# A second cross-attention in one kernel: split products for queries and outputs, a regrouped order of fills, and exponentials taken head by head

**Profiler page.** One profiled execution on the slowest core, in us unless ns is written; L12 is line 12 of the kernel. 1 busy time (PEld: TensorE's weight loads), 2 busy tenths in 40 slices (PEclk: granted clock), 3 DMA queues, 4 the chain that ended last, 5 costly groups with the idle time before them and its releaser, 6 DMA issues. The chain is left out here.

```text
span 3913.7 us, 63024 instructions
## 1 busy us (share of the span) xinstructions
PE 3687.4 (94%) x22012; PEld 2948.3 (75%) x22012; DVE 2914.7 (74%) x4556; ACT 1886.7 (48%) x2672; POOL 1103.2 (28%) x1045
## 2 busy tenths in 40 slices
PE   7899999999889999999979999859999999999998
PEld 4556666666478889889965555559999999999998
DVE  5577766676668788787737887477888888888885
ACT  2555555565445555554425454214444444444443
POOL 2222211222001111111005665233334434433331
PEclk9999999999899999999989999869999999999999
DMA  4000001000248787786641231137777767776774
GB/s 164 29 32 14 30 33 35 32 8 22 81 163 277 244 283 250 258 279 207 205 145 52 76 97 55 43 99 219 229 234 237 237 211 237 235 238 208 237 238 129
DMA packets 387284, 597.36 MB, mean 153 GB/s; under 512 B 26592, under 2 KB 192544, under 8 KB 386849
## 3 DMA queue, kind: packets, MB, share of 16 engines
q1 hardware_dynamic: 352865, 522.21, 39.9%
q0 software_dynamic: 24864, 58.54, 6.9%
q10 hardware_dynamic: 9368, 14.33, 1.0%
HBM read 535.88 MB, written 59.12 MB: 152 GB/s over the span
## 5 line engine op out<-in xcount | busy, mean ns | idle before, releaser
L1550 PE MATMUL bank<-e_xh,e_WH 128*128 128x256 f32 x1984 | 563.5, 284 | 10.3 <-DVE e_xl L1417 10.3
L1386 DVE TENSOR_TENSOR e_all<-e_all_raw,e_WH 128x2048 fp32r<-128x2048 f32 x240 | 545.5, 2290 | 35.7 <-ACT e_WH L1380 35.5
L1550 PE MATMUL bank<-e_xl,e_WH 128*128 128x256 f32 x1984 | 562.4, 283 | 0.0
L1550 PE MATMUL bank<-e_xh,e_all 128*128 128x256 f32 x1984 | 562.4, 283 | 0.0
L1380 ACT ACTIVATE e_WH<-e_all_raw 128x2048 fp32r<-128x2048 f32 x240 | 458.1, 1910 | 153.2 <-DMA e_all_raw<-in_w 152.9
L1603 PE MATMUL bank<-e_WH,e_hh 128*128 128x512 f32 x1192 | 473.6, 397 | 0.0
L1603 PE MATMUL bank<-e_WH,e_hl 128*128 128x512 f32 x1192 | 468.4, 393 | 0.0
L1550 PEld LDWEIGHTS bank<-e_xh,e_WH 128*128 128x128 f32 x1984 | 379.3, 191 | 15.5 <-issue 10.9
L1550 PEld LDWEIGHTS bank<-e_xl,e_WH 128*128 128x128 f32 x1984 | 379.3, 191 | 0.9
L1550 PEld LDWEIGHTS bank<-e_xh,e_all 128*128 128x128 f32 x1984 | 379.3, 191 | 0.0
L1627 ACT ACTIVATE e_sil<-bank 128x256 f32<-128x256 f32 x248 | 95.3, 384 | 374.6 <-PE bank L1550 360.0
(11 more groups left out here) (390 smaller groups left out, 9309.7 us busy)
## 6 DMA issues: line engine op xcount, KB each, us to landing
e_all_raw<-in_w SPq DMA_DIRECT2D x320, 512.0 KB, 4.6
f_wl_raw<-in_w SPq DMA_DIRECT2D x120, 1024.0 KB, 5.9
e_all_raw<-in_w SPq DMA_DIRECT2D x80, 1024.0 KB, 5.4
e_rest_raw<-in_w SPq DMA_DIRECT2D x72, 1024.0 KB, 5.5
f_X<-in_x SPq DMA_DIRECT2D x32, 256.0 KB, 2.7
f_R<-in_x SPq DMA_DIRECT2D x32, 256.0 KB, 4.3
x<-f_R SPq DMA_DIRECT2D x32, 256.0 KB, 2.0
a_X<-x SPq DMA_DIRECT2D x32, 256.0 KB, 4.9
```

The costliest lines, as they stand in the source:

```text
L1386: dve.tensor_tensor(self.WL(p), self.raw(p), self.WH(p).bitcast(F32), ALU.subtract).then_inc(self.w_ready.sem, 1)
L1550: mm = nc.tensor.matmul(up[n % RING][:, q * ROWS:q * ROWS + ROWS], w, xx[:, c, :], start=(c == 0 and i == 0), stop=(c == DC - 1 and i == 2))
```

**Starting point.**

| what | value |
|---|---|
| median of three runs | 3909.21 us (3907.58 to 3912.58) |
| profiled execution: its own time, its span | 3915.45 us, 3913.7 us |
| TensorE matmul busy over the span | 3687.4 us (94%) |
| VectorE, ScalarE, GpSimd busy over the span | 2914.7 us (74%), 1886.7 us (48%), 1103.2 us (28%) |
| scores of the second attention: first and last start | 2055.3 us, 2486.9 us |

**Reference program.**

```python
def _L1_xattn_ref(x, y, wq, bq, wk, bk, wv, bv, wo, bo):
    q = (x @ wq + bq).reshape(B, SQ, N_HEADS, D_HEAD)
    k = (y @ wk + bk).reshape(B, SKV, N_HEADS, D_HEAD)
    v = (y @ wv + bv).reshape(B, SKV, N_HEADS, D_HEAD)
    scores = jnp.einsum('bqhd,bkhd->bhqk', q, k) / jnp.sqrt(jnp.asarray(D_HEAD, x.dtype))
    attn = jax.nn.softmax(scores, axis=-1)
    out = jnp.einsum('bhqk,bkhd->bqhd', attn, v).reshape(B, SQ, D_EMBED)
    return out @ wo + bo
...
x = x + jnp.tanh(g_xattn[0]) * _L0_xattn_ref(ctx_768, _layernorm(x, axis=-1), ...)
x = x + jnp.tanh(g_ffn[0]) * _L0_ffn_ref(_layernorm(x, axis=-1), ...)
x = x + jnp.tanh(g_xattn[1]) * _L1_xattn_ref(_layernorm(x, axis=-1), ctx_768, ...)
x = x + jnp.tanh(g_ffn[1]) * _L1_ffn_ref(_layernorm(x, axis=-1), ...)
```

**Patch.** Products. The query and output products take three float32r products for one float32 product: high by high, high by low, low by high. The weights are rounded and their low parts computed once at the start of the stage (ScalarE, then VectorE). The transposed input and the attention output are written as a high and a low part by two operations each; VectorE does both for "yt" and for two of four "pv", and the low part alone for the other two, whose high part ScalarE writes.

Softmax. VectorE finds the negated greatest score; ScalarE reads the scores from PSUM and takes one exponential per head, with the greatest as bias and the sum accumulated: 8 instructions a step in place of one. The subtraction and the sum on VectorE go. The scale moves into the query. The scores' banks are given back after the exponential, before it was after the subtraction. GpSimd's product with the inverse sums is issued one step later in its order.

Order. Each step has one q or o fill. The values are loaded batch by batch into three buffers.

```diff
-FILLS1 = ((("q", 2), ("r", 1), ("nt", 3)),
-          (("q", 3), ("yt", 0), ("r", 2)),
-          (("pv", 2), ("yt", 1), ("pv", 3), ("yt", 2), ("r", 3)),
-          (("yt", 3), ("o", 0), ("q", 0)),
-          (("o", 1),),
-          (("o", 2), ("nt", 0)),
-          (("o", 3), ("nt", 1)),
-          (("q", 1), ("pv", 0), ("pv", 1), ("r", 0), ("nt", 2)))
+FILLS1 = ((("q", 2), ("r", 3)),
+          (("q", 3), ("pv", 2)),
+          (("pv", 3), ("yt", 0), ("o", 0)),
+          (("o", 1), ("yt", 1)),
+          (("o", 2), ("yt", 2), ("nt", 0)),
+          (("o", 3), ("yt", 3), ("r", 0), ("nt", 1)),
+          (("q", 0), ("pv", 0), ("r", 1), ("nt", 2)),
+          (("q", 1), ("pv", 1), ("r", 2), ("nt", 3)))
...
+VALUES_DVE = (("pv", 0), ("pv", 1))
+KEYS_AT = 3
...
             def _(pe):
...
                     if u >= 2:
-                        pe.wait_ge(centred, u - 1)
+                        pe.wait_ge(exp_done, u - 1)
...
                         for c in range(DC):
-                            mm = nc.tensor.matmul(m, wq[:, c, a * P:a * P + P], xT[:, c, :], start=(c == 0), stop=(c == DC - 1))
+                            for j, (w, x) in enumerate(((wq_h, xh), (wq_h, xl), (wq_l, xh))):
+                                mm = nc.tensor.matmul(m, w[:, c, a * P:a * P + P], x[:, c, :], start=(c == 0 and j == 0),
+                                                      stop=(c == DC - 1 and j == 2))
...
                         for c in range(DC):
-                            mm = nc.tensor.matmul(m, OT[:, c, a * P:a * P + P], wo[:, c, :], start=(c == 0), stop=(c == DC - 1))
+                            for j, (o, w) in enumerate(((OTh, wo_h), (OTh, wo_l), (OTl, wo_h))):
+                                mm = nc.tensor.matmul(m, o[:, c, a * P:a * P + P], w[:, c, :], start=(c == 0 and j == 0),
+                                                      stop=(c == DC - 1 and j == 2))
...
             def _(act):
...
                 def exp(u):
-                    act.wait_ge(centred, u + 1)
-                    act.activation(Pr[:, u % 3, :, :, :], Pr[:, u % 3, :, :, :], ACT.Exp, scale=DH1 ** -0.5).then_inc(exp_done, 1)
+                    act.wait_ge(max_done, u + 1)
+                    if u >= 3:
+                        act.wait_ge(turned[1], u - 2)
+                    for h in range(2):
+                        for g in range(4):
+                            col = slice(4 * h + g, 4 * h + g + 1)
+                            e = act.activation(Pr[:, u % 3, h, g, :], Sb[u % 2][:, h, g, :], ACT.Exp, bias=nmax[:, u % 3, col],
+                                               accum_out=ssum[:, u % 3, col])
+                    e.then_inc(exp_done, 1)
...
                     elif kind == "pv":
 
-                        x = act.activation(OT[:, a, :], m, ACT.Identity, bias=bv[:, a:a + 1])
+                        act.activation(OTh[:, a, :], m, ACT.Identity, bias=bv[:, a:a + 1]).then_inc(o_high[1], 1)
+                        return
...
                         if u is not None:
                             keep_turned(u, 0)
-                        short = rest[0][0] in ("pv", "yt")
+                        short = rest[0][0] == "pv"
                         if short:
-                            empty(n, rest.pop(0))
-                        if s == BEFORE_EXP:
-
-                            if u is not None:
-                                keep_turned(u, 1)
                             empty(n, rest.pop(0))
                         if softmax(n):
                             exp(STEPS1 * n + s)
                         if not short:
                             empty(n, rest.pop(0))
-                        if u is not None and s != BEFORE_EXP:
+                        if u is not None:
                             keep_turned(u, 1)
...
             def _(dve):
...
-                def centre(u):
-                    flat8 = smax[:, u % 3, :].rearrange("p (h g) -> p h g", h=2)
+                def greatest(u):
                     dve.wait_ge(s_done, u + 1)
-                    dve.tensor_reduce(flat8, Sb[u % 2], AX.X, ALU.max).then_inc(max_done, 1)
-                    dve.wait_ge(max_done, u + 1)
-                    if u >= 3:
-                        dve.wait_ge(turned[1], u - 2)
-                    dve.tensor_tensor(Pr[:, u % 3, :, :, :], Sb[u % 2], flat8.unsqueeze(3).to_broadcast([P, 2, 4, CL]), ALU.subtract)\
-                        .then_inc(centred, 1)
-
-                def total(u):
+                    dve.tensor_reduce(nmax[:, u % 3, :].rearrange("p (h g) -> p h g", h=2), Sb[u % 2], AX.X, ALU.max, negate=True)\
+                        .then_inc(max_done, 1)
+
+                def inverse(u):
                     dve.wait_ge(exp_done, u + 1)
-                    dve.tensor_reduce(ssum[:, u % 3, :].rearrange("p (h g) -> p h g", h=2), Pr[:, u % 3, :, :, :], AX.X, ALU.add)\
-                        .then_inc(sum_done, 1)
-                    dve.wait_ge(sum_done, u + 1)
                     dve.reciprocal(rinv[:, u % 3, :], ssum[:, u % 3, :]).then_inc(rinv_done, 1)
...
+                def low(n, f):
...
+                    if kind == "yt":
+                        dve.wait_ge(filled[bk_], c_)
+                        dve.tensor_copy(xh[:, :, a * P:a * P + P], chunks(m)).then_inc(x_high, 1)
+                        dve.wait_ge(x_high, QT * i + a + 1)
+                        x = dve.tensor_tensor(xl[:, :, a * P:a * P + P], chunks(m), xh[:, :, a * P:a * P + P].bitcast(F32), ALU.subtract)
+                    else:
+                        if f in VALUES_DVE:
+                            dve.wait_ge(filled[bk_], c_)
+                            dve.tensor_scalar(OTh[:, a, :], m, bv[:, a:a + 1], None, ALU.add).then_inc(o_high[0], 1)
+                        dve.wait_ge(o_high[a // 2], 2 * i + a % 2 + 1)
+                        x = dve.scalar_tensor_tensor(OTl[:, a, :], m, bv[:, a:a + 1], OTh[:, a, :].bitcast(F32), ALU.add, ALU.subtract)
+                    x.then_inc(emptied[bk_], 1)
```

More of the change, by code:

```diff
@@ L1768 @@
 PLAIN = 4
-FILLS1 = ((("q", 2), ("r", 1), ("nt", 3)),
-          (("q", 3), ("yt", 0), ("r", 2)),
-          (("pv", 2), ("yt", 1), ("pv", 3), ("yt", 2), ("r", 3)),
-          (("yt", 3), ("o", 0), ("q", 0)),
-          (("o", 1),),
-          (("o", 2), ("nt", 0)),
-          (("o", 3), ("nt", 1)),
-          (("q", 1), ("pv", 0), ("pv", 1), ("r", 0), ("nt", 2)))
+FILLS1 = ((("q", 2), ("r", 3)),
[7 rows of a table added]
 FILL1_ORDER = [f for step in FILLS1 for f in step]
-LATE = {("nt", 3): 2, ("r", 1): 2, ("r", 2): 2, ("r", 3): 2, ("q", 2): 0, ("q", 3): 0, ("pv", 0): 0, ("pv", 1): 0, ("q", 0): -1,
-        ("q", 1): -1, ("yt", 0): -1, ("yt", 1): -1, ("yt", 2): -1, ("yt", 3): -1}
-BEFORE_EXP = 2
+LATE = {("r", 3): 2, ("q", 2): 0, ("q", 3): 0, ("pv", 0): 0, ("pv", 1): 0, ("q", 0): -1, ("q", 1): -1,
+        ("yt", 0): -1, ("yt", 1): -1, ("yt", 2): -1, ("yt", 3): -1}
+VALUES_DVE = (("pv", 0), ("pv", 1))
 NORM3_AT = {4: 0, 5: 1, 6: 2, 7: 3}
[L1783 to L1786, removed]
+KEYS_AT = 3
+BIAS1_AT = {4: (2, 0), 5: (2, 1), 7: (2, 2), 0: (1, 3)}
+ADD_AT = {6: (2, 0), 7: (2, 1), 0: (1, 2), 1: (1, 3)}
+ROOT1_AT = {0: (1, 0), 1: (1, 1), 2: (1, 2), 3: (1, 3)}
+NORM1_AT = {1: (1, 0), 2: (1, 1), 3: (1, 2), 4: (1, 3)}
 def attention1(nc, k, ins):
@@ L1793, in attention1 @@
         sem = lambda n: sems.enter_context(nc.semaphore("a1_" + n))
-        wq, wo, gw = sb("wq", [P, DC, D]), sb("wo", [P, DC, D]), sb("gw", [P, DC, E])
+        wide = lambda v: v[:, :].rearrange("p (c n) -> p c n", c=DC)
+        wq_h, wo_h, gw = sb("wq_h", [P, DC, D], F32R), sb("wo_h", [P, DC, D], F32R), sb("gw", [P, DC, E])
+        (wq_raw, wq_l), (wo_raw, wo_l) = (map(wide, two_kinds(nc, ctx, n, DC * D)) for n in ("a1_wq_l", "a1_wo_l"))
         bq = sb("bq", [P, DC])
         bv, bo, bf = sb("bv", [P, DC]), sb("bo", [P, D]), sb("bf", [P, D])
-        kT, V = sb("kT", [P, DC, B * CL]), sb("V", [CL, B, D])
+        kT, V = sb("kT", [P, DC, B * CL]), sb("V", [CL, 3, D])
         kcur = sb("kcur", [P, 2, DC, 2, CL])
@@ L1803, in attention1 @@
         veps3, rstd3 = sb("veps3", [P, QT]), sb("rstd3", [P, QT])
-        xT, qT = sb("xT", [P, DC, S]), sb("qT", [P, DC, S])
+        xh, xl, qT = sb("xh", [P, DC, S], F32R), sb("xl", [P, DC, S], F32R), sb("qT", [P, DC, S])
         Pr = sb("Pr", [P, 3, 2, 4, CL])
-        smax, ssum, rinv = sb("smax", [P, 3, HS]), sb("ssum", [P, 3, HS]), sb("rinv", [P, 3, HS])
+        nmax, ssum, rinv = sb("nmax", [P, 3, HS]), sb("ssum", [P, 3, HS]), sb("rinv", [P, 3, HS])
         PT = sb("PT", [P, 2, HS, S])
-        OT, N3, N3T = sb("OT", [P, DC, S]), sb("N3", [P, 2, D]), sb("N3T", [P, 2, DC, P])
+        OTh, OTl = sb("OTh", [P, DC, S], F32R), sb("OTl", [P, DC, S], F32R)
+        N3, N3T = sb("N3", [P, 2, D]), sb("N3T", [P, 2, DC, P])
         bank = k.bank
@@ L1816, in attention1 @@
         k_ready = sem("k_ready")
+        w_high, wq_low, wo_low, x_high, o_high = \
```

(83 more changed lines are left out.)

**After the run.** New time over old: 1.0027, so close to no change.

The changed kernel takes 3921.84 us (median of 8 runs), the kernel before 3910.32 us in the same comparison: ratio 1.0027, 95% interval 1.0018 to 1.0037. It is slower by 11.5 us, 0.3%, small but clear of the noise. The profiled span grew from 3913.7 to 3921.9 us.

What follows compares the result with a forecast made beforehand. TensorE was taken to bound the second attention: 64 fills freeing 0.63 us each give 40 us, less 16 to 24 us of waits and 2 us for splitting weights, net about 20 us less: 3888 us, 8 in 10 between 3866 and 3918.

Steps and rivals of the forecast that it cites:

- TensorE bounds the stage: Second attention: TensorE busy 38.96 of 40 us at full clock in the middle; a float32 query or output fill takes 3.43 us.
- A split fill: Query or output fill as 12 float32r products 0.23 us apart: 2.8 us, freeing 0.63 us in each of 64.
- 2 to 3 us of waits a batch: Second attention: waiting gives back 2 to 3 us a batch, 16 to 24 us in all.
- near 80%: VectorE in the second attention loses two passes a step, gains the low parts, and stays near 80% busy.
- The 0.7 us for a query's bank emptied late: Steps 6 and 7: query fill emptied behind eight exponentials, so the third fill finds its bank late, 0.7 us each.
- the first output fill: It waits for ScalarE's high part, then VectorE's low part, near 1.5 us more.
- the split products are worth 40 us before waits: Query and output fills of the second attention: 0.63 us freed on TensorE in each of 64, 40 us, the whole gain.
- a step of exponentials costs ScalarE 3.6 us: Eight exponentials of 0.45 us replace one of 1.0 us; accumulator reads partly on top; ScalarE busy about 36 of 40 us.
- the forecast's strongest rival: Reads fully on top: exponentials 5.2 us a step, ScalarE bounds at about 57 us a batch, near 3935 us; slower given 0.17.
- splitting the weights costs about 2 us at the start: Start of the second attention: splitting the weights adds 2 us.

**Why the prediction was wrong.**

The forecast was 3888 us, about 20 us less, and faster at 0.68; measured were 3921.84 us, 11.5 us more, outside the range of 3866 to 3918.

The main cause: in the new order VectorE's operations on the residual stream collide with GpSimd. The change takes the inverse sums on VectorE just ahead of the normalisations and the additions of gathered rows, and that inverse is what GpSimd's product with it (1.8 us) waits for. So GpSimd's product runs in the same microseconds as VectorE's operations that read SBUF, which are then held up: the normalisation of the input, that of the result and the addition had means of 1202, 1144 and 1886 ns, where the kernel before had 539, 933 and 883 and a run with GpSimd's work cut down had 508, 496 and 733. Behind them stand the operations that empty TensorE's banks; TensorE waits up to 3.3 us for one. With only the line of the inverse moved behind those operations (the mended order, below) the kernel took 3894.62 us in place of 3921.84, 27 us less and more than the whole loss. With GpSimd's work cut down, the stretch of scores fell by 35.1 us; the same cut took 6.4 us from the kernel before.

Step by step:

- That TensorE bounds the stage, and a float32 fill takes 3.43 us there: right for the kernel before. A split fill took 2.92 us where 2.8 was forecast, so 0.51 us and not 0.63 was freed in each of 64.
- That this would reach the end but for 2 to 3 us of waits a batch: this is the step that failed. Batches 2 to 5, in which VectorE adds gathered rows, took 62.4 to 65.1 us in place of 57.9 to 58.2. The sum priced only waits for ScalarE and for low parts, and had no term for VectorE's own operations becoming longer beside GpSimd; of VectorE it asked only how busy it would be. The share was forecast well (near 80%, measured 77%), and was no answer: in one step of 9.60 us VectorE was busy 9.07, with 3.92 of them in an operation of 0.5 us of work.
- The waits that were priced were mis-sized as well. The 0.7 us for a query's bank emptied late showed as no gap between TensorE's products in the middle of the stage, and the first output fill waited 0.7 us and not 1.5. But the transposes of the normed result waited up to 1.4 us for low parts, three times a batch. In the mended order the waits for low parts come to 19.8 us of 280, about 4.1 us a batch by my estimate (batches of 58.2 us), which is as much as the eight split fills of a batch free (8 times 0.51).
- That the split products are worth 40 us before waits: after the mend they are worth nothing that was measured. With the products back in float32 in the mended order the kernel took 3886.45 us, against 3894.62 with split ones, with overlapping intervals. TensorE was then busy 276.8 of 280 us, 56.5 us a batch; with split products batches 3 to 5 took 58.1 to 58.4. In batch 1, in which no gathered rows are added, the split products gave the shorter time, 54.1 against 55.8 us.
- That a step of exponentials costs ScalarE 3.6 us, or in the forecast's strongest rival 5.2, with the reads of the sums on top, so that ScalarE bounds the stage and the time is near 3935 us: mis-sized, 2.7 us measured, and ScalarE was busy 62% in the middle of the stage and not 90. With one exponential a step in place of eight, batches 3 to 5 did not become shorter and the time was 3921.98 us. That the measured time lies nearer to this rival's than to the forecast is chance; its mechanism did not occur.
- That splitting the weights costs about 2 us at the start: the first scores came 2.4 us later than before. Against float32 products in the same order, splitting weights and inputs together costs 4.7 us there (23.9 and 19.2 us from the first transpose to the first scores).
- Not in the forecast at all: the new order shortens batch 0 by 9.1 us and the way from the last scores to the end by 16.0 us. Both remain with float32 products (8.3 and 15.8 us), so they belong to the order or the softmax; which of the two was not tried. They hide part of the loss, and they, not the split products, make the mended order faster than the kernel before.

The low clock (0.91 of full in the middle of the stage) looks like a second cause, since scores behind a wait took 1.97 us and not 1.08. With extra products put into the waits the clock rose to 0.96 and batches 3 to 5 still took 64.9 to 65.2 us. VectorE was busy 18.0 of 19.9 us there in steps 4 and 5 of a batch, so it most likely set their length. The clock is mostly a consequence of the waits; a share of a microsecond or two a batch stays open.

**What to carry to other kernels.**

When an engine is given fewer operations, look at what its remaining ones now run beside: a signal moved ahead of other operations of its engine can start another engine in exactly their time. Price the operations by the time that they take while the neighbour works (a mean can hide two cases), and read from the order of issue which ones stand between a wait and its release. A faster product on the bounding engine is worth only what is left after the engine that must prepare its operands and empty its banks.

**What the runs showed of the hardware.**

A VectorE operation that meets GpSimd was not slowed in proportion, it was either held up or not. A normalisation of 0.5 us took 3.92 us while a gather, an addition of 1.29 us and a product of 1.80 us followed one another on GpSimd, and it ended 0.3 us after the last of them; the other normalisations of the input took 0.49 to 0.50 us or 3.63 to 3.91, and nothing between. A gather alone held nothing up: in the mended order four additions that began inside a gather of 1.06 us took 0.74 us each. Affected were operations from SBUF to SBUF with one or two tensor inputs (508 to 1202 ns and 733 to 1886 ns on average). The statistics, with one SBUF input, took 694 ns in every kernel, and operations that read a bank of PSUM kept theirs (about 0.69 us for the low part of the input).

The Trainium skill, "SBUF — State Buffer", section "Who interferes with whom", says that VectorE and GpSimd share one pair of SBUF ports under an exclusive lock, and that whichever comes second is blocked for the other's whole instruction; it names tensor_scalar, where it runs in a mode that uses two ports, and operations with two SBUF inputs as operations that it can hold up. This case's traces agree for both kinds: the normalisation of 0.5 us that took 3.92, and the addition of two SBUF inputs that took 2.28 us beside a product of 1.98. That page speaks of one instruction; here 3.92 us passed, longer than any one of GpSimd's three. That the ports are the reason is the page's statement; the runs show only who is held up, and by whom, and not in which mode the normalisation ran.
